# One-hots one edge group ahead in the mixing rounds, queries behind the second group, key weights loaded among the last row stores

### What is the reference?

```python
xn = _layernorm(x)
# messages: per relation r a block-diagonal weight, summed into the destination
agg = segment_sum(h[edge_src] * edge_norm[:, None], edge_rel * N + edge_dst, R * N)
gnn = einsum('rnbi,rbio->nbo', agg, W)
...
# mix: linear attention over all nodes, 8 heads of 32 channels
q = elu(q) + 1.0;  k = elu(k) + 1.0
kv = einsum('nshd,nshm->nhmd', k, v);  ksum = sum(k, axis=1)
t = einsum('nlhd,nhmd,nlh->nlhm', q, kv, 1.0 / (einsum('nlhd,nhd->nlh', q, ksum) + EPS_ATTN))
x1 = layer_norm(t + x, ln1_g, ln1_b)
h = gelu(x1 @ W1.T + b1)
mix = layer_norm(h @ W2.T + b2 + x1, ln2_g, ln2_b)
...
x = x + gnn + mix
x = x + ffn(_layernorm(x))      # gate, top 2 of 8 experts, 256 -> 1024 -> 256
```

### Which lines change?

The key weights and the node mask get a semaphore of their own and are loaded before the last two row stores; the keys wait for them alone. The wait for the other constants moves behind the keys (TensorE, VectorE) and behind the first query (ScalarE). In the mixing rounds VectorE builds the first group of round i + 1 inside round i, ahead of `choose_early` and `mix_y`, and makes the query of the next round at its end. TensorE makes the next query ahead of the third group instead of at the round's end; ScalarE takes `hidden` behind the two square roots. The second turn of the rows to be sent moves behind the third group and uses the usual bank. A window is taken one group later.

```diff
--- before.py
+++ after.py
@@ -37,7 +37,7 @@
 
 
 KB = P // HD
-CONSTS = 17
+CONSTS = 15
 LAST_ROWS = 64
 AHEAD = 5
 SCALES_AHEAD = 4
@@ -66,7 +66,7 @@
 
 def window_group(d):
     r = DISPATCH[d][1]
-    return EARLY if r is None else KG + RB * r
+    return EARLY if r is None else KG + RB * r + 1
 
 
 def sent_group(d):
@@ -262,6 +262,7 @@
         x_loaded = [sem(f"x_loaded{k}") for k in range(len(X_CUTS) - 1)]
         msg_w_loaded, bias_loaded, const_loaded, edges_loaded = (
             sem("msg_w_loaded"), sem("bias_loaded"), sem("const_loaded"), sem("edges_loaded"))
+        keys_loaded = sem("keys_loaded")
         ranges_stored, ranges_loaded = sem("ranges_stored"), sem("ranges_loaded")
 
         iota_ready, idx_ready, ranges_ready, zeros_ready = (sem("iota_ready"), sem("idx_ready"),
@@ -369,13 +370,15 @@
 
             y_v = y_dram.rearrange("(n r) c -> n r c", r=R)
             for t in range(NT):
+                if t == NT - 2:
+                    for dst, name in ((wkvT, "wkvT"), (nodemask, "nodemask")):
+                        sp.dma_start(dst[tuple(slice(None) for _ in a[name].shape)], a[name]).then_inc(keys_loaded, 16)
                 j, rows_kept = t % LG, (P if t < NT - 1 else LAST_ROWS)
                 sp.wait_ge(y0_kept, t + 1)
                 sp.wait_ge(y1_kept, t + 1)
                 sp.dma_start(y_v[t * P:t * P + rows_kept], ys[0:rows_kept, j, :, :]).then_inc(y_stored[j], 16)
             sp.dma_start(vecs[:, :, :], a["vecs"][:, 0:4, :]).then_inc(const_loaded, 16)
-            for dst, name in ((wkvT, "wkvT"), (ones, "ones"), (blockmask, "blockmask"), (nodemask, "nodemask"),
-                              (wqT, "wqT"), (b1T, "b1T"), (w1T, "w1T"), (w2T, "w2T"),
+            for dst, name in ((ones, "ones"), (blockmask, "blockmask"), (wqT, "wqT"), (b1T, "b1T"), (w1T, "w1T"), (w2T, "w2T"),
                               (wg, "wg"), (bg, "bg"), (eb1T, "eb1T"), (capcol, "capcol"),
                               (iota8, "iota8"), (padrows, "padrows"), (upper, "upper"), (eb2, "eb2")):
                 sp.dma_start(dst[tuple(slice(None) for _ in a[name].shape)], a[name]).then_inc(const_loaded, 16)
@@ -599,7 +602,7 @@
                 if t + 1 < NT:
                     turned_kept(t + 1)
                 message(t)
-            act.wait_ge(const_loaded, 16 * CONSTS)
+            act.wait_ge(keys_loaded, 32)
             act.wait_ge(zeros_ready, 3)
             act.activation(xn[:, NT - 1, C:C + 1], nodemask[:, :], ACT.Copy).then_inc(mask_kept, 1)
 
@@ -682,20 +685,16 @@
             act.activation(gT.rearrange("p k c n -> p (k c n)"), turn_bank, ACT.Copy).then_inc(gT_ready, 1)
             query(0)
             act.wait_ge(bias_ready, 1)
+            act.wait_ge(const_loaded, 16 * CONSTS)
             for i in range(ROUNDS + 2):
                 stage = [i - r if r is not None else None for _, r in DISPATCH]
                 for d in range(LAST_D):
                     if stage[d] == 1:
                         scale_rows(d)
+                    if stage[d] == 3:
+                        halved(d)
                 if 1 <= i <= ROUNDS:
                     hidden_turned(i - 1)
-                    hidden(i - 1)
-                for d in range(LAST_D):
-                    if stage[d] == 1:
-                        turned(d, 0)
-                        turned(d, 1, q_bank)
-                    if stage[d] == 3:
-                        halved(d)
                 if i < ROUNDS:
                     spread(i, stats1, mv1, rs1, dev1)
                 for d in range(LAST_D):
@@ -703,11 +702,17 @@
                         deviation(d)
                 if i >= 2:
                     spread(i - 2, stats2, mv2, rs2, dev2)
+                if 1 <= i <= ROUNDS:
+                    hidden(i - 1)
                 for d in range(LAST_D):
                     if stage[d] == 1:
-                        turned(d, 2)
+                        turned(d, 0)
                 if i + 1 < ROUNDS:
                     query(i + 1)
+                for d in range(LAST_D):
+                    if stage[d] == 1:
+                        turned(d, 1)
+                        turned(d, 2)
             e_reg = act.alloc_register("act_expert")
 
             def early_weights(v):
@@ -814,7 +819,7 @@
                 if t + 1 < NT:
                     turn0(t + 1)
 
-            pe.wait_ge(const_loaded, 16 * CONSTS)
+            pe.wait_ge(keys_loaded, 32)
             pe.wait_ge(zeros_ready, 3)
             pe.wait_ge(y0_kept, NT)
             pe.wait_ge(y1_kept, NT)
@@ -948,9 +953,6 @@
 
 
             pe.wait_ge(ranges_loaded, 16)
-            for c in range(CC):
-                last = pe.transpose(b2_bank[:, c * P:(c + 1) * P], vecs[:, 2, c * P:(c + 1) * P], ident[:, :])
-            last.then_inc(b2_turned, 1)
             keys(0)
             for t in range(NT):
                 if t + 1 < NT:
@@ -960,6 +962,10 @@
                 if t == 0:
                     pe.wait_ge(mask_kept, 1)
                 summed(t)
+            pe.wait_ge(const_loaded, 16 * CONSTS)
+            for c in range(CC):
+                last = pe.transpose(b2_bank[:, c * P:(c + 1) * P], vecs[:, 2, c * P:(c + 1) * P], ident[:, :])
+            last.then_inc(b2_turned, 1)
             query(0)
             pe.wait_ge(gs_ready, 1)
             for k in range(CC):
@@ -1002,20 +1008,21 @@
                 for d in range(LAST_D):
                     if stage[d] == 1:
                         rows_turn(d, 0)
-                        rows_turn(d, 1, bank=q_bank)
                     if stage[d] == 2:
                         gate(d)
+                if i + 1 < ROUNDS:
+                    query(i + 1)
                 group(KG + RB * i + 2)
+                for d in range(LAST_D):
+                    if stage[d] == 1:
+                        rows_turn(d, 1)
+                    if stage[d] == 3:
+                        pe.wait_ge(placed, d + 1)
                 if 1 <= i <= ROUNDS:
-                    for d in range(LAST_D):
-                        if stage[d] == 3:
-                            pe.wait_ge(placed, d + 1)
                     mix_y(i - 1)
                 for d in range(LAST_D):
                     if stage[d] == 1:
                         rows_turn(d, 2)
-                if i + 1 < ROUNDS:
-                    query(i + 1)
 
 
             def turn(n, seg):
@@ -1181,7 +1188,7 @@
             dve.wait_ge(iota_ready, 4)
             dve.wait_ge(dstf_ready, 1)
             dve.wait_ge(bias_added, NT)
-            dve.wait_ge(const_loaded, 16 * CONSTS)
+            dve.wait_ge(keys_loaded, 32)
 
             def add_pair(p):
 
@@ -1460,13 +1467,13 @@
             ch_p = flags()
             ch_p.link(dve.memset(before[:, LG, :], 0.0))
             ch_p.link(dve.memset(rows[:, :, :, C:ROW], 0.0))
-            dve.wait_ge(b2_turned, 1)
-            dve.tensor_tensor(lnb, vecs[:, 1, :], vecs[:, 2, :], ALU.add).then_inc(dve_r, 1)
             for t in range(NT):
                 if t % 2 == 0:
                     edges(t // 2)
                 if t + 1 < NT:
                     keys(t + 1)
+            dve.wait_ge(const_loaded, 16 * CONSTS)
+            dve.tensor_tensor(lnb, vecs[:, 1, :], vecs[:, 2, :], ALU.add).then_inc(dve_r, 1)
             dve.wait_ge(kv_summed, NT)
             for c in range(CC):
                 last = dve.tensor_copy(gs[:, c, :], g_banks[c][:, 0:C + 1])
@@ -1487,6 +1494,7 @@
             dve.engine_nop().then_inc(kvr_ready, 1)
 
             chosen = {}
+            query(0)
             for i in range(ROUNDS + 2):
                 stage = [i - r if r is not None else None for _, r in DISPATCH]
                 stored = 0
@@ -1494,11 +1502,7 @@
                     if stage[d] == 0:
                         window(d, g)
                         stored = d + 1
-                if i:
-                    edges(KG + RB * i, stored)
-                if i < ROUNDS:
-                    query(i)
-                edges(KG + RB * i + 1)
+                edges(KG + RB * i + 1, stored)
                 if i < ROUNDS:
                     attended(i)
                 for d, (g, _) in enumerate(DISPATCH):
@@ -1507,9 +1511,6 @@
                         if d == LAST_D - 1:
                             steps_planned(ch_p)
                 edges(KG + RB * i + 2)
-                for d, (g, _) in enumerate(DISPATCH):
-                    if stage[d] == 2:
-                        chosen[d] = choose_early(d, g)
                 if i < ROUNDS:
                     mix_x1(i)
                 for d in range(LAST_D):
@@ -1518,8 +1519,15 @@
                         dve.reciprocal(rs3, rs3).then_inc(rs_ready, 1)
                 if i >= 2:
                     mix_out(i - 2)
+                if i + 1 < ROUNDS + 2:
+                    edges(KG + RB * (i + 1))
+                for d, (g, _) in enumerate(DISPATCH):
+                    if stage[d] == 2:
+                        chosen[d] = choose_early(d, g)
```

(2 more changed lines are left out.)

### What does the profiler show before the change?

How to read it: one execution, slowest core, us unless ns; L and a number is a source line. 1 busy time by engine, 2 the same in 40 slices (tenths; PEclk the granted TensorE clock), 3 DMA queues, 4 the chain that set the end, 5 groups by cost and what they waited for, 6 DMA issues and landing times.

```text
span 1094.5 us, 19242 instructions
## 1 busy us (share of the span) xinstructions
PE 881.8 (81%) x5024; PEld 758.0 (69%) x5025; DVE 526.2 (48%) x1878; ACT 321.6 (29%) x743; POOL 557.3 (51%) x585
## 2 busy tenths in 40 slices
PE   4883699888778677565699999999719999999995
PEld 2441577666567566454588888888618989899995
DVE  4761344477877777684544644444322222222221
ACT  2441122134334242321132222222203434344332
POOL 4453775667655067477777777777141212122121
PEclk9999899999989888787899999999858999999998
DMA  8789432333322124133766566667421344433221
GB/s 297 328 348 307 137 101 75 86 92 96 103 72 78 38 83 129 56 102 97 286 186 192 186 188 184 191 192 236 145 89 35 111 112 115 116 106 111 39 34 25
DMA packets 57436, 150.58 MB, mean 138 GB/s; under 512 B 11463, under 2 KB 34519, under 8 KB 49368
## 3 DMA queue, kind: packets, MB, share of 16 engines
q0 software_dynamic: 29072, 65.35, 22.9%
q1 hardware_dynamic: 22336, 44.64, 11.5%
q10 hardware_dynamic: 5960, 39.80, 9.6%
HBM read 105.60 MB, written 44.15 MB: 137 GB/s over the span
## 4 chain that ended last, share of the span: by engine, by line
PE 66%; DVE 13%; issue 5%; DMA 4%; ACT 3%; SPq 2%; DVEq 2%; ACTq 2%; POOL 1%; POOLq 0%
PE banks L844 18%; PE banks L1045 16%; PE banks L1037 16%; PE banks L806 4%; PE banks L867 2%; DMA ys<-expert_rows 2%; DVE oh L1210 2%; PE banks L906 1%; PE banks L796 1%; DMA ln2b<-in_vecs 1%; PE banks L1024 1%; DVE scratch L1296 1%; PE banks L860 1%; DVE scratch L1270 1%; PE banks L888 1%
## 5 line engine op out<-in xcount | busy, mean ns | idle before, releaser
L514 POOL DMA_INDIRECT ys<-rel_messages,idx x392 | 378.2, 965 | 171.3 <-issue 123.8
L844 PE MATMUL banks<-ys,oh 128*128 128x256 f32 x976 | 252.0, 408 | 107.2 <-DVE oh L1210 106.0
L844 PEld LDWEIGHTS banks<-ys,oh 128*128 128x128 f32 x976 | 189.0, 202 | 150.6 <-issue 126.3
L729 ACT ACTIVATE ys<-banks,eb1T 128x128 f32<-128x128 f32 x432 | 155.3, 367 | 359.0 <-PE banks L1037 334.0
L1210 DVE TENSOR_SCALAR oh<-iota,dstf,ew 128x128 f32 x488 | 142.6, 357 | 74.4 <-issue 41.5
L562 POOL DMA_INDIRECT out<-scratch,toki x34 | 52.6, 1548 | 211.5 <-DVEq L1658 195.6
L1037 PE MATMUL banks<-ys,xnT 128*128 128x128 f32 x896 | 111.7, 284 | 7.7 <-ACT ys L729 6.3
L1037 PEld LDWEIGHTS banks<-ys,xnT 128*128 128x128 f32 x896 | 108.8, 199 | 10.6 <-ACT ys L729 7.7
L1037 PE MATMUL banks<-ys,xn 128*128 128x128 f32 x832 | 100.0, 277 | 6.3 <-ACT ys L729 6.3
L1037 PEld LDWEIGHTS banks<-ys,xn 128*128 128x128 f32 x832 | 96.9, 192 | 8.7 <-ACT ys L729 7.9
L1045 PE MATMUL banks<-xnT,ys 128*128 128x256 f32 x448 | 101.3, 379 | 0.0
(11 more groups left out here) (202 smaller groups left out, 931.1 us busy)
## 6 DMA issues: line engine op xcount, KB each, us to landing
rel_messages<-ys SPq DMA_DIRECT2D x24, 1024.0 KB, 4.4
xnT<-in_ew ACTq DMA_DIRECT2D x18, 1024.0 KB
xn<-in_ew ACTq DMA_DIRECT2D x18, 1024.0 KB, 7.2
ys<-expert_rows SPq DMA_DIRECT2D x56, 132.0 KB, 2.8
ys<-rel_messages,idx POOLq DMA_INDIRECT x392
out<-acc SPq DMA_DIRECT2D x5, 640.0 KB, 3.5
acc<-in_x SPq DMA_DIRECT2D x1, 1280.0 KB, 14.6
expert_rows<-padrows SPq DMA_DIRECT2D x9, 132.0 KB, 1.7
```

The source lines that it names most:

```text
L514: pool.indirect_dma_start(out=ring[:, q % SL, j, :], out_offset=None, in_=y_dram[:, :], in_offset=bass.IndirectOffsetOnAxis(ap=idx[:, c:c ...
L729: act.activation(h[:, m, :], up_banks[m % UB][:, m // UB * P:m // UB * P + P], ACT.Gelu, bias=eb1T[:, bass.ds(e, 1), m:m + 1].rearrange("p ...
L844: mm = pe.matmul(banks[:, bass.ds(p % 2, 1), 0:C], oh[:, k % 2, j, :], ring[:, slot, j, :] if isinstance(slot, int) else ring[:, bass.ds(s ...
```

### How fast was the old version?

| | |
|---|---|
| time, median of 3 runs | 1094.39 us (1093.97 to 1094.9) |
| the profiled execution | 1096.28 us, span 1094.5 us |
| busy in the span: TensorE / VectorE | 881.8 us (81%) / 526.2 us (48%) |
| ScalarE / GpSimd | 321.6 us (29%) / 557.3 us (51%) |
| mean granted TensorE clock | 0.934 of full |
| first gather of messages | at 98.8 us |
| first one-hot | at 122.19 us |
| queries (line 880), first and last | at 209.8 and 467.2 us |

### What did the forecast say?

The prediction took VectorE to hold the path in the mixing rounds, and engines to wait for constants ahead of the keys: 1094.4 - 10 (keys) - 20 (rounds) = 1064 us, between 1042 and 1082.

### Did it help?

New time over old: 0.976, so faster.

The changed kernel takes 1068.2 us (median of 4 runs, 1067.29 to 1069.05), the kernel before 1094.52 us beside it: a ratio of 0.976, 95% interval 0.9743 to 0.9777, or 26.3 us less.

What follows compares the result with a forecast made beforehand.

Steps and rivals of the forecast that it cites:

- The gap ahead of the keys: Ahead of the keys, engines wait for constants (TensorE 20.3 us, VectorE 24.1 us); loading key weights and node mask earlier saves 10 us.
- The rounds: In the mixing rounds, most of VectorE's 24.2 us waiting for TensorE goes, and some short gaps: 20 us off.
- That VectorE holds the path of the rounds: In the mixing rounds VectorE, busy 75.25 of 100 us against TensorE's 70.06, was said to set the path.
- some of the short gaps: In the mixing rounds, some short gaps around ScalarE's table loads were to go too, with no size of their own.
- The query's place: In the rounds, groups touching two node tiles keep VectorE waiting, as the query now stands ahead of their second one-hots; no size.
- The other side: In 13 rounds, Gelu behind a square root delays the second matmul, 3 us more each: 1123 us; slower given 0.08.
- Both savings: The 10 us ahead of the keys and 20 us in the rounds lie on the path; expert steps start equally earlier.

### Why the forecast held, and which term of it was too large

**The main cause.** The change saves 26.3 us in two parts that add up within the noise. About 12 us are the keys' weights: with the new loads and waits alone the kernel took 1083.8 us, 0.9891 of the kernel before. The rest, 12 to 14 us, is the order of the mixing rounds (with that alone 1082.6 us, 0.9893), and there the step that nothing replaces is VectorE's early group, the one-hots of the next round's first group: with everything else of the change kept and those one-hots moved back behind the residual and the query, the kernel took 1083.1 us (0.988), no better than the loads alone. The early group is not enough by itself either: put alone into the kernel before, it gave 5.3 us (0.9952).

**The gap ahead of the keys: forecast 10 us, measured 11.9.** The step was that engines stand 20 to 24 us for constants that the keys don't need, and that half of it stays because the first gather comes late. So it is: the first one-hot moved from 122.19 to 110.57 us, and in front of it now stand 8.0 us of waiting for the first gather. The gathers were issued at the same times before, so that wait had lain under the one for the constants.

**The rounds: forecast 20 us, measured 11.7 alone and about 14 in the whole.** The early group works as forecast, but the size was too large. The forecast took TensorE's 72.6 us of waiting for one-hots as no measure and summed what VectorE, said to hold the path of the rounds, waits for TensorE: 13.1 + 7.8 + 3.3 = 24.2 us, most of which was to go. The last two went whole. The first did not shrink but grew to 16.3 us: it belongs to groups that touch two node tiles, where VectorE can't make the second set of one-hots before TensorE has used the first, and being one group ahead doesn't help with that. The forecast had named these groups and then left them in the sum. Over the rounds VectorE's waits for TensorE fell from 26.6 to 17.4 us, by 9.2 and not by 20.

**That VectorE holds the path of the rounds: true of the changed kernel rather than of the one before.** It was inferred from busy shares (75.25 of 100 us against TensorE's 70.06). The chain that ended last runs about 132 us on TensorE and 101 us on VectorE in the rounds before, and 62 and 155 us after. TensorE and VectorE took turns; the change takes products of groups out of the chain (from 26.6% to 12.7% of it) and leaves VectorE's own work. That the total came within 4 us of the forecast is therefore in part luck: the term of the rounds was some 6 to 8 us too large, that of the keys 2 us too small.

**What the forecast had only as "some of the short gaps".** VectorE also waited 9.0 us for ScalarE: 5.6 for the Tanh of the expert weights, the rest for square roots and the query's exponential. In the changed kernel that is zero, as large a fall as that for TensorE: 9.2 + 9.0 = 18.2 us, against a rounds' stretch that is 17.6 us shorter. The two figures are near each other by chance in part. VectorE's waits for its own earlier instructions rose from 7.5 to 15.2 us, 9.8 of it ahead of the early group, for its own last adding to `acc`; its other gaps fell by some 4 us and its busy time by 2.9 us. And where the work stays the same, idle time must fall with the stretch: such a sum says where the time went, not what took it out. That the moves on both sides need each other is shown by the kernels with a part of them:

- With the early group alone (0.9952 of before) VectorE waited 9.7 us less for TensorE but 2.4 us more for ScalarE.
- With all but the early group, ScalarE's waits were down to 1.3 us and those for TensorE up from 26.6 to 35.2.
- With the early group and the Tanh ahead of the Gelu, 0.9921; with the early group and VectorE's choice and query moved instead, 0.9965.

What carries the rest, between 0.9921 and the 0.9893 of the whole order, was not told apart: the intervals overlap. The later second turn of the rows to be sent had no run of its own.

An engine's queue is strict first in, first out on ScalarE and VectorE: so the Trainium skill, PSUM — Partial Sum Buffer, section Engine vs sequencer instructions. The trace agrees for ScalarE: a Tanh of 0.2 us stood behind the Gelus and held VectorE up to 3.6 us, and with the Tanh moved ahead of them that wait was gone.

**The query's place.** The forecast said that the query, now ahead of the third group, makes the two-tile groups wait longer. With the query put back to the round's end the kernel took 1069.1 us (0.9756), no change, and that wait was 14.3 us for 16.3. Its place is close to free both ways.

**The other side: Gelu behind the square roots makes the second product late, 1123 us.** It did not come. With Gelu put back in front the kernel took 1070.0 us (0.9754), the same as the changed kernel, and no wait of VectorE for the second product is left in either. With Gelu behind, ScalarE loads the square root's table while VectorE is still at its statistics, so that the load is in nobody's way. The timeline of a changed round shows it (start, us, engine, instruction, idle before):

```profile
314.96 1.28 ACT L641 ACT_TABLE_LOAD   x1
...
320.18 0.48 ACT L641 ACTIVATE scratch<-scratch,eps 128x2 f32<-128x2 f32 x2 [3.94 <-DVE scratch L1280]
320.52 1.14 DVE L1217 TENSOR_SCALAR oh<-iota,dstf,ew 128x128 f32 x4 [0.38 <-issue]
320.68 1.28 ACT L653 ACT_TABLE_LOAD   x1
...
321.92 0.15 DVE L1301 RECIPROCAL scratch<-scratch 128x2 f32<-128x2 f32 x1
```

The roots are there 0.5 us after the statistics, while VectorE still builds one-hots. Before, load and roots followed the Gelu and copies of the rows to be sent, and VectorE stood 1.02 us for them in a like round (two such waits in all, 1.7 us).

**Both savings were to reach the end: they did.** From the end of the rounds on, both kernels take the same, 580.25 and 580.10 us.

### What carries over to other kernels?

Where two engines feed each other in turn, the wait of one of them is not what can be had (TensorE's was 72.6 us here, and 12 to 14 us came of it; much of it moved to other waits). Follow the chain that ended last to see who carries the path, rather than the busy shares; sum what that engine waits for, and leave out the waits that a shared buffer makes. Give the starved engine its next piece before the pacing one turns to a long chain; then look at the third engine too, since a short operation late in its queue can take back part of the gain (with ScalarE's Tanh ahead of its Gelu the early group gave 8.6 us in place of 5.3, with intervals that just overlap). Let a wait name only the loads that the next step reads.

### What did the runs show of the hardware?

- A table load of ScalarE took 1283 ns each time (x14, x13 and x12 in the rounds of the kernel before). Where its data were there, the next ACTIVATE began right behind it (load at 341.85 us, ACTIVATE at 343.14), and 12 or 13 such loads together had 0.2 us of idle time before them. The Trainium skill, ScalarE: Activation LUTs, section What ACT_TABLE_LOAD costs, gives the same 1283 ns, and about 1380 ns more for a drain with each switch; of that drain these traces show nothing.
- Plans moved 28.9 us earlier (VectorE's last step of the plan from 508.9 to 480.0 us), the first tile of the expert steps only 22.1 us (528.5 to 506.4), the second again 28.1 us (546.97 to 518.85). In part GpSimd's queue was in the way: at the end of the rounds it issues gathers without a pause and comes to the ready rows 4 us late (before: 0.4 us). The timeline of GpSimd, changed kernel, where the last slots were written at 475.7 us:

```profile
476.14 0.95 POOL L517 DMA_INDIRECT ys<-rel_messages,idx  x1 [0.30 <-issue]
477.39 0.95 POOL L517 DMA_INDIRECT ys<-rel_messages,idx  x1 [0.30 <-issue]
478.65 0.95 POOL L517 DMA_INDIRECT ys<-rel_messages,idx  x1 [0.30 <-issue]
479.90 1.00 POOL L497 DMA_INDIRECT expert_rows<-dispatch,sloti  x1 [0.30 <-issue]
```

  and the last of its scatters, issued at 491.46 us, landed after 6.82 us, where the one of before took 2.45. What that cost the first tile came back with the second, whose load took 3.28 us and not 8.64. Why the loads were quicker was not tried.
